# Four graph layers on eight cores: graph 1's rounded half and first products placed ahead of a weight's half and two turns

**Profile.** One profiled execution on the slowest core, in us unless ns is written; L12 is line 12 of the kernel. 1 busy time (PEld: TensorE's weight loads), 2 busy tenths in 40 slices (PEclk: granted clock), 3 DMA queues, 4 the chain that ended last, 5 costly groups with the idle time before them and its releaser, 6 DMA issues.

```text
span 136.6 us, 3369 instructions; the slowest of 8 cores (134.8 to 136.6 us)
## 1 busy us (share of the span) xinstructions
PE 127.8 (94%) x1119; PEld 115.7 (85%) x1119; DVE 115.8 (85%) x404; ACT 91.5 (67%) x249; POOL 76.1 (56%) x154
## 2 busy tenths in 40 slices
PE   5986699899999999999999999999999999999980
PEld 5974689898889697896878869797999999999970
DVE  1698698889999998879899999998788889967993
ACT  3062735388799999799899997982462843683430
POOL 2215177609799579112254969571818789667700
PEclk9999869999999999999999999999999999999998
DMA  3698799640000000000000000000000000101113
GB/s 129 204 285 254 216 298 258 55 37 0 5 2 0 2 5 2 0 0 5 0 0 0 10 0 5 0 0 0 0 5 0 0 5 0 38 15 65 43 38 115
DMA packets 7500, 7.16 MB, mean 52 GB/s; under 512 B 694, under 2 KB 7356, under 8 KB 7484
## 3 DMA queue, kind: packets, MB, share of 16 engines
q1 hardware_dynamic: 7484, 6.95, 18.6%
HBM read 5.90 MB, written 1.05 MB: 51 GB/s over the span
## 4 chain that ended last, share of the span: by engine, by line
PE 85%; DMA 6%; SPq 4%; DVE 1%; ACT 1%; issue 1%; DVEq 0%
PE work L871 52%; PE work L857 15%; PE work L960 6%; PE work L975 6%; DMA adj_n<-in_adj 6%; PE work L948 2%; SPq L336 2%; PE work L983 1%; PE work L919 1%; SPq L330 1%; PE work L884 1%; SPq L339 1%; ACT xt_hl L476 1%; DVE spare L844 1%; SPq L332 0%
## 5 line engine op out<-in xcount | busy, mean ns | idle before, releaser
L509 ACT ACTIVATE heads<-heads,s_neg 128x256 f32<-128x256 f32 x64 | 31.7, 503 | 0.6 <-POOL s_neg L393 0.6
L739 DVE CUSTOM_DVE_ANT_0 heads<-work,adj_n 128x256 f32<-128x256 f32 x64 | 23.4, 418 | 2.2 <-PE work L960 2.0
L871 PE MATMUL work<-w_h,xt_hl 128*128 128x256 f32 (+1 forms) x144 | 19.5, 283 | 0.0
L871 PEld LDWEIGHTS work<-w_h,xt_hl 128*128 128x128 f32 x144 | 17.8, 189 | 0.1
L476 ACT ACTIVATE xt_hl<-work 128x512 fp32r<-128x512 f32 x12 | 7.0, 594 | 16.1 <-PE work L857 15.9
L871 PE MATMUL work<-w_v,xt_hl 128*128 128x384 f32 (+1 forms) x96 | 17.3, 325 | 0.1
L857 PE MATMUL work<-ident,heads 128*128 128x128 f32 x128 | 17.3, 274 | 0.0
L857 PEld LDWEIGHTS work<-ident,heads 128*128 128x128 f32 x128 | 14.3, 140 | 1.4 <-issue 1.0
L871 PEld LDWEIGHTS work<-w_v,xt_hl 128*128 128x128 f32 x96 | 14.7, 194 | 0.7 <-DVE w_v L636 0.3
L393 POOL TENSOR_SCALAR s_neg<-s_top 128x2 f32<-128x2 f32 x32 | 7.2, 227 | 12.0 <-DVE s_top L739 12.0
L871 PE MATMUL work<-left_hl,adj_hl 128*128 128x258 f32 (+1 forms) x96 | 13.2, 284 | 0.0
(11 more groups left out here) (140 smaller groups left out, 300.4 us busy)
## 6 DMA issues: line engine op xcount, KB each, us to landing
x_even<-in_x SPq DMA_DIRECT2D x4, 256.0 KB, 6.1
adj_n<-in_adj SPq DMA_DIRECT2D x4, 256.0 KB, 7.9
heads<-in_L_gnn_Wk SPq DMA_DIRECT2D x4, 256.0 KB, 8.7
out_x<-x_even SPq DMA_DIRECT2D x8, 128.0 KB, 1.8
edge_rows<-in_L_gnn_bk SPq DMA_DIRECT2D x3, 128.0 KB, 6.8
heads<-in_L_gnn_W_v SPq DMA_DIRECT2D x1, 256.0 KB, 3.0
heads<-in_L_gnn_Wv SPq DMA_DIRECT2D x1, 256.0 KB, 5.9
heads<-in_L_gnn_Wq SPq DMA_DIRECT2D x1, 256.0 KB, 8.0
```

Of the source, the lines that this page charges most:

```text
L509: last = nc.scalar.activation(row_slot(g, h)[:, at], row_slot(g, h)[:, at], ACT.Exp, bias=s_neg[:, g, h, r:r + 1], accum_out=s_sum[:, g, r ...
L739: last = nc.vector.tensor_tensor_reduce(row_slot(g, h)[:, r * N:(r + 1) * N], scores_ps(g, h)[:, r * N:(r + 1) * N], adj_n[:, g, r, :], SC ...
L871: last = nc.tensor.matmul(dst[:, r], lhs(p, k, r), rhs(q, k, r), start=begins, stop=ends)
```

**Timings so far.**

- time, median of 3 runs: 138.96 us (138.82 to 138.98)
- the profiled execution's own time: 138.37 us
- its span on the slowest core (core 3): 136.6 us (the cores: 134.8 to 136.6)
- PE (TensorE) busy: 127.8 us, 94%
- DVE (VectorE) busy: 115.8 us, 85%
- ACT (ScalarE) busy: 91.5 us, 67%
- POOL (GpSimd) busy: 76.1 us, 56%
- granted TensorE clock, 13.0 to 15.0 us: 1.00
- 15.0 to 17.0 us: 0.77
- 17.0 to 19.0 us: 0.50
- 19.0 to 21.0 us: 0.88
- chain that ended last: PE 85%, DMA 6% (the load of an adjacency), SyncE's queue 4%

**Task.**

```python
h = jnp.maximum(_layernorm(x, axis=-1), 0.0)
x = x + _L0_gnn_ref(h, adj, W_qk, W_v)

def _L0_gnn_ref(x, adj_matrix, W_qk, W_v):
    qk = jnp.einsum('bnd,ed->bne', x, W_qk)
    q, k = jnp.split(qk, 2, axis=-1)
    v = jnp.einsum('bnd,ed->bne', x, W_v)
    scores = jnp.einsum('bnd,bmd->bnm', q, k) * inv_scale
    w = jnp.sum(scores * adj_matrix, axis=-1, keepdims=True)
    w = jax.nn.softmax(w, axis=1)
    return w * v
```

**Change tried.** Five numbers of the plan are changed. Nothing is computed in another way, and no step goes to another engine.

- ScalarE: `split_hi` of K's weight (k1) goes from 1295 to 1409, behind `xt0_hi` of graph 1 (1408). `adj_t` of graph 2 goes from 1478 to 1599, behind `split_hi` of o1 (1527) and `w_exp` of graph 0 (1579).
- TensorE: `bias_turn` goes from 1387 to 1486 and `adj_turn` of graph 2 from 1416 to 1487. Both now stand behind `w_all` of graph 0 (1463) and `v0_mm` of graph 1 (1485), and ahead of `vrow_mm` (1631).
- VectorE: `bias_cols` goes from 1440 to 1532, behind `xt0_lo` of graph 1 (1470) and `w_max` of graph 0 (1530), and ahead of `split_lo` of k1 (1563).

```diff
-    "split_hi": (604, 1237, 1295, 1058, 1527, 2763, 3005, 4394, 3111), "turn0": (628, 1345, 1726, 2273),
+    "split_hi": (604, 1237, 1409, 1058, 1527, 2763, 3005, 4394, 3111), "turn0": (628, 1345, 1726, 2273),
...
-    "adj_turn": (740, 1768, 1416, 2888), "xt0_lo": (796, 1470, 1947, 2398), "v0_mm": (825, 1485, 1889, 2930),
-    "adj_t": (845, 1836, 1478, 2956), "adj_hi": (908, 1900, 1643, 3057), "adj_lo": (987, 2285, 1815, 3345),
+    "adj_turn": (740, 1768, 1487, 2888), "xt0_lo": (796, 1470, 1947, 2398), "v0_mm": (825, 1485, 1889, 2930),
+    "adj_t": (845, 1836, 1599, 2956), "adj_hi": (908, 1900, 1643, 3057), "adj_lo": (987, 2285, 1815, 3345),
...
-    "near_mm": (1263, 2109, 2191, 3335), "bias_turn": (1387,), "w_own": (1405, 2286, 2321, 3517),
-    "load_edge": (1407,), "bias_cols": (1440,), "w_all": (1463, 2358, 2380, 3757), "w_max": (1530, 2518, 2551, 3831),
+    "near_mm": (1263, 2109, 2191, 3335), "w_own": (1405, 2286, 2321, 3517), "load_edge": (1407,),
+    "w_all": (1463, 2358, 2380, 3757), "bias_turn": (1486,), "w_max": (1530, 2518, 2551, 3831), "bias_cols": (1532,),
```

**Outcome.** The kernel now needs 0.79% more time.

The change makes the kernel slower, by 0.8%. Over 20 runs each the kernel before took 138.63 us in the median and the changed one 139.72 us; the ratio is 1.0079, with a 95% interval from 1.0048 to 1.0110, about 1.1 us. The prediction was 138.3 us with a range of 137.5 to 139.1.

A forecast was written before the change was run, and what follows sets the result against it. The prediction took TensorE (94% busy) as the bound over the span, with the change acting in one of its few gaps. 138.96 - 0.6 (VectorE) - 0.1 (clock) gave about 138.3 us, range 137.5 to 139.1.

The forecast's parts named there:

- K's remainder, before at 16.15, then comes at about 16.2: nothing gained.: VectorE: the remainder of K's weight loses a 1.19 us wait, but the bias copy stands until near 16.0, so no gain.
- TensorE takes up work at 14.0 in place of 14.82, 0.8 us off the gap.: TensorE, before the spread of graph 0's scores: wait of 1.85 us for the third adjacency shortened by 0.8 us.
- The same work follows, only in another order.: TensorE, after the spread: the work behind the shortened gap is unchanged except for its order.
- GpSimd's remainder falls into that wait; the normalization may take 0.74.: VectorE: GpSimd's output-weight remainder starts earlier, normalization takes 0.74 in place of 1.57 us; up to 0.8 us, 0.6 counted.
- The clock, booked as 0.1 us in favour.: TensorE's granted clock, 0.77 in the products and 0.50 after: a shorter gap may spare some of that, 0.1 us.
- The way to a slower kernel that the prediction named: Clock still falls, eight products take 2.37 us, VectorE held at bias copy until about 17.1: 139.8 us; chance of slower 0.18.

**Why the prediction was wrong.**

The main cause of the 1.1 us is the new place of the bias turn and the bias copy. With the two put back alone the ratio to the kernel before goes from 1.0079 to 1.0010, and the mean span of the cores at full clock (mean granted clock above 0.992) from 135.95 to 135.48 us, against 135.35 before. With this part alone put into the kernel before, they go to 136.46.

It acts on two queues. VectorE, whose queue runs in order, stands at the copy until TensorE has done graph 1's eight products and the bias turn: 1.12 us on a core at full clock, 2.33 us on one with a fallen clock. With the copy moved out of the way and TensorE's order left as changed, the cores at full clock came down by 0.27 us. And on TensorE the bias turn stands between the products and what follows: with it put back, graph 2's turn comes 3.91 us behind the spread of graph 0's summed scores in place of 4.21. The second cause is the third adjacency's turn, also behind the products now and in the PSUM bank of the products that follow it (0.34 us at full clock). The third is the clock, which fell on 37% of the cores in place of 16%.

The steps of the prediction:

- **"K's remainder, before at 16.15, then comes at about 16.2: nothing gained." This step failed, and it carries the result.** The time after was about right: 15.6 to 16.6 us on the six profiled cores at full clock. The time before was not: 16.15 came from the slowest core, where K's weight had landed late and VectorE had stood 1.19 us for graph 1's half behind it. On the seven others K's remainder (the remainder of K's weight, on VectorE) started at 14.8 to 15.9 us. On all eight, the slowest too, it started 0.8 to 0.9 us after the spread of graph 0's summed scores; after, it starts 2.1 us behind the spread on all six. A wait of VectorE that was booked as free costs 1.2 us there. Before, VectorE's chain is what TensorE waits for in this stretch, as the chain of waits of core 1 shows:

```profile
15.21 0.60 DVE w_k L636
15.81 1.47 DVE spare L670 x2
...
18.55 0.79 DVE x_odd L608 x2
...
19.38 2.36 PE work L871 x12
```

- **"TensorE takes up work at 14.0 in place of 14.82, 0.8 us off the gap."** The 14.0 was about right, the gain too large: the slowest core had the latest adjacency. The spread started at 14.44 us in the mean of the seven cores at full clock before and at 14.12 in that of the six after: 0.3 us. It now waits 0.93 to 0.99 us for VectorE's w_col, which the change doesn't make earlier.
- **"The same work follows, only in another order."** Wrong by a wait. The adjacency's turn and the next products (vrow, of a bias with the output weight) share a PSUM bank. Before, the turn was early enough for that to be hidden; now that it stands behind graph 1's products, the vrow products wait 0.69 us for ScalarE's copy, 1.16 on a core where the output weight landed late. With the turn in another bank, alone, the cores at full clock go from 135.95 to 135.61 us. The chain of waits after, on core 3, goes through it and not through VectorE:

```profile
14.71 1.39 PE work L871 x8
16.10 0.15 PE work L913
16.25 0.60 PE work L857 x4
...
16.87 0.61 ACT adj_t L480
...
17.52 1.13 PE work L919 x4
```

The chain of waits after, on core 4, goes through the bias copy and VectorE:

```profile
16.00 0.17 PE work L913
...
16.20 0.17 DVE bias_col L640
16.36 1.04 DVE w_k L636
```

So the change made two paths longer at once. On three of the six cores at full clock TensorE's queue with the wait for the bank ends last, and the products of K's weight start 11.5 us behind the spread. On two VectorE's chain does, and on core 0 ScalarE's queue, where the adjacency's copy now stands behind the output weight's half and that weight came late; these three are at 12.0. Before it was 10.5 to 11.0. The mean is 11.73 against 10.87, 0.86 longer, less the 0.32 that the spread came earlier: 0.54, of the 0.60 us by which those cores ended later. This is also why moving the bias copy alone further back gave only 0.27 us: with it the products of K's weight start 11.5 us behind the spread on every core at full clock, where TensorE's queue puts them. The bias turn and copy put back and the bank changed together gave 0.89, and 135.06 us, 0.29 less than before.
- **"GpSimd's remainder falls into that wait; the normalization may take 0.74."** Right in kind: 0.73 us in place of 1.55 on six of the eight cores. Elsewhere GpSimd still met VectorE: on core 0, where the output weight landed late, the normalization took 1.55 again, on core 7 it took 1.13, and on core 4 K's remainder took 1.13 us in place of 0.68. Where it came, this gain (0.8 us, and 0.27 on the scaling of graph 0's weights behind it) nearly paid for the wait: graph 0's sum starts 4.33 to 4.35 us behind the spread on three cores, 4.2 to 4.3 before on six of the seven. It was booked as a gain on top of nothing lost, and is smaller than the wait that opened for it; on the three others the sum starts 5.15 to 5.32 us behind the spread. The Trainium skill (SBUF — State Buffer, Who interferes with whom) says that a VectorE instruction of the tensor_scalar kind may, where its operands meet the conditions for it, hold a port pair that it shares with GpSimd, and that one with two inputs in SBUF contends with GpSimd's reads; the rows agree in both cases, 1.55 against 0.73 and 1.13 against 0.68 us.
- **The clock, booked as 0.1 us in favour.** Of the wrong sign. With the change 37% of the cores had a fallen clock (a mean of 0.992 or less) and 16% before, and a fallen core ends 1.35 us behind the others. The bias turn and the adjacency's turn no longer break up TensorE's stand before the spread, which is now one of 0.93 to 0.99 us on all eight cores. With it filled by six idle transpositions 12% fell in place of 37%, at an unchanged 135.95 us at full clock; the mean of the slowest core came down by 0.26 us of the 0.91 that the change had added to it.
- **The way to a slower kernel that the prediction named** (the products at half clock, VectorE held at the copy) is what happened on two of the eight profiled cores, where K's remainder started at 18.5 and 18.9 us, later than the 17.1 named. Its error was to make the half clock a condition: at full clock the same hold costs too. That its time, 139.8 us, is close to the 139.72 measured is in part luck: it counted 0.8 us on a start of 138.96, and the longer series has 1.1 us on 138.63, with most cores at full clock.

What stays open is why the clock falls on one core and not on its neighbour. In the profiled run six of the eight cores kept it with the same stand of nearly 1 us ahead of the products.

**What to carry to other kernels.**

Read the stretch of a change on several cores, and above all on one at full clock: the slowest core shows where that one run was unlucky, and its times are a false baseline for all the others. When a step is moved behind other work, look at every in-order queue that waits for it, not only at the one it leaves: a copy of 0.14 us held VectorE for 1.12 us. And when a fix of one wait gives less than it should, look for a second queue that has become as long: here VectorE's and TensorE's had. And when two steps share a PSUM bank, their distance in the plan is part of what hides the copy between them.

**What the runs showed of the hardware.**

Waits of about 1 us on TensorE stood ahead of stretches whose granted clock was at the lower level of 1.2 GHz, on some cores: on core 2 of the changed kernel TensorE stood 1.30, 0.28 and 0.99 us ahead of the products, and the stretch from 15 to 17 us was granted 0.56. Core 3 stood 0.98 us at the same place and kept the full clock. Six useless transpositions in such a gap brought the cores with a fallen clock from 37% to 12% at no cost that could be measured at full clock. On 8 cores how often a core falls matters as much as the price: with 16% of the cores fallen 8 of 47 runs had none that fell, with 37% only 1 of 15, and the slowest core is the time.
